# Two slices of the first half's experts between units of self-attention, gate products on GpSimd there

### Which function is being tuned?

```python
x = x + xattn(layernorm(x), ctx)          # 16 heads of 8, 6404 keys
x = x + causal_attention(layernorm(x))    # 16 heads of 8
nx2 = layernorm(x)
gates = dense top-2 softmax of nx2 @ gate_W
for e in range(8):
    h = gelu(nx2 @ fc1[e].T + b1[e])      # 512 wide
    moe += (h @ fc2[e].T + b2[e]) * gates[:, e]
return x + moe
```

### What does the change do?

`SLICES = 2` groups of eight chunks (experts 0 and 1, then 2 and 3, of the first half) are put into the list, one after unit 4, one after unit 5. They may start only once the first half's post stages are done, and the modelled spacing of these is shortened; `order2()` also models TensorE at 2.4 GHz. In a slice GpSimd multiplies by the gates, which ScalarE has copied from PSUM to SBUF; the slice's sum is copied to `YT`. The loop after the last unit does the remaining 48 chunks, with the second half's post stages in its first 13; the first half's output is finished inside the loop (`EARLY_OUT`) and no longer after it.

```diff
-POST_AT = (1, 4, 7, 11, 14, 18, 23, 26)
+
+SLICES = 2
+PER_SLICE = 2 * FC
+SLICED = SLICES * PER_SLICE
+POST_AT = tuple(SLICED + k for k in (0, 1, 2, 6, 7, 9, 11, 12))
+EARLY_OUT = (E * FC + 3, E * FC + 5, E * FC + 6)
...
 def order2():
...
+    main = []
+    for u in range(UNITS):
+        for kt in range(kts2(u // NG) + 1):
+            main += [("score", u, (kt, t)) for t in range(PAIRS) if kt < kts2(u // NG)]
+            main += [("values", u, kt - 1)] if kt else []
+        if NG <= u < NG + SLICES:
+            main += [("moe", u - NG, l) for l in range(-1, PER_SLICE + 1)]
...
+    post = [(2000, 1400), (5000, 2900), (8000, 5400), (15000, 1400), (18000, 1700), (22000, 3600), (27500, 800),
+            (29500, 600)]
...
-    post = [(10000, 1500), (14000, 2000), (20000, 3500), (26000, 1500), (30000, 3000), (36000, 4500),
-            (42000, 800), (46000, 800)]
...
+            if w == "moe" and post_stage == len(post):
+                starts.append((max([now, scores[2], dve if (u, x) == (0, -1) else 0.0] + [gelu[u, x] + 700 if 0 <= x < PER_SLICE else 0.0]),
+                               2, main[0]))
+        if not starts:
+            now = post_start + post[post_stage][0]
+            continue
...
+        if w == "moe" and 0 <= x < PER_SLICE:
+            dve = max(dve, gelu[u, x]) + 700
+            now = max(start + pe(QH, 4) * (x + 2 < PER_SLICE), dve + HANDOVER) + pe(QH, 4)
...
+        gates = Vf[:, 2048:2048 + 2 * QH].rearrange("p (k n) -> p k n", k=2)
+        YT = Vf[:, 2048 + 2 * QH:2048 + 3 * QH]
...
             for what, u, x in ITEMS2:
+                if what == "moe" and 0 <= x < PER_SLICE:
+                    m, e = PER_SLICE * u + x, 2 * u + x // FC
+                    pool.wait_ge(S["g_copied"], e + 1)
+                    pool.wait_ge(S["h_gelu"], m + 1)
+                    if m >= 4:
+                        pool.wait_ge(S["h_used"], m - 3)
+                    pool.tensor_tensor(PRf[:, (4 + m % 4) * QH:(5 + m % 4) * QH], PRf[:, (m % 4) * QH:(m % 4 + 1) * QH],
+                                       gates[:, e % 2, :], ALU.mult).then_inc(S["h_gated"], 1)
                 if what != "score" or x[1] != PAIRS - 1:
                     continue
...
+                if what == "moe":
+                    m, e = PER_SLICE * u + x, 2 * u + (x > 0)
+                    if x < 0:
+                        act.wait_ge(S["av_done"], ABASE2[NG + u + 1])
+                    if x in (-1, 1):
+                        act.wait_ge(S["g_psum"], e + 1)
+                        if e >= 2:
+                            act.wait_ge(S["h_gated"], FC * (e - 1))
+                        act.activation(gates[:, e % 2, :], ps[:, 6, :], ACT.Copy).then_inc(S["g_copied"], 1)
+                    for k in ((m + 1, m + 2) if x < 0 else (m + 2,) if x + 2 < PER_SLICE else ()):
+                        gelu(k, 4 + k % 2)
+                    continue
...
-            for m in range(NHALF * E * FC):
+            for m in range(SLICED, NHALF * E * FC):
                 if m in POST_AT:
                     post(POST_AT.index(m), 1)
...
+                gelu(m, m % 4)
+            act.wait_ge(S["h_used"], NHALF * E * FC)
+            act.activation(XT[:, QH:], ps[:, 7, :], ACT.Copy).then_inc(S["yt_copied"], 1)
...
+                if what == "moe" and t == PER_SLICE:
+                    dve.wait_ge(S["h_used"], PER_SLICE * (u + 1))
+                    if u:
+                        dve.wait_ge(S["y_part"], u)
+                        dve.tensor_tensor(YT, YT, ps[:, ACC, :], ALU.add).then_inc(S["y_part"], 1)
+                    else:
+                        dve.tensor_copy(YT, ps[:, ACC, :]).then_inc(S["y_part"], 1)
...
-            for m in range(NHALF * E * FC):
-                if m in POST_AT:
-                    next(post1)
-                dve.wait_ge(S["h_gelu"], m + 1)
-                dve.wait_ge(S["g_psum"], m // FC + 1)
-                if m >= 4:
-                    dve.wait_ge(S["h_used"], m - 3)
-                dve.tensor_tensor(PRf[:, (4 + m % 4) * QH:(5 + m % 4) * QH],
-                                  PRf[:, (m % 4) * QH:(m % 4 + 1) * QH],
-                                  ps[:, 4 + (m // FC) % 2, :], ALU.mult).then_inc(S["h_gated"], 1)
...
+            for m in range(SLICED, NHALF * E * FC):
+                if m in POST_AT:
+                    next(post1)
+                if m == EARLY_OUT[0]:
+                    dve.wait_ge(S["h_used"], E * FC)
+                    dve.wait_ge(S["y_part"], SLICES)
+                    dve.tensor_tensor(XT[:, 0:QH], ps[:, 6, :], YT, ALU.add).then_inc(S["yt0_ready"], 1)
+                if m == EARLY_OUT[2]:
+                    half_out(0, 6)
+                dve.wait_ge(S["g_psum"], m // FC + 1)
+                gated(m, ps[:, 4 + (m // FC) % 2, :])
+            half_out(1, 1)
...
             for what, u, x in ITEMS2:
+                if what == "moe":
+                    m = PER_SLICE * u + x
+                    if x < 0:
+                        pe.wait_ge(S["moe_in"], 48)
+                        pe.wait_ge(S["exp_done"], SBASE2[NG + u + 1])
+                        gate(2 * u, 6)
+                        for k in (m + 1, m + 2):
+                            up(k, 4 + k % 2, 2)
+                    elif x < PER_SLICE:
+                        if x == 1:
+                            pe.wait_ge(S["g_copied"], 2 * u + 1)
+                            gate(2 * u + 1, 6)
+                        if x + 2 < PER_SLICE:
+                            up(m + 2, 4 + m % 2, 2)
+                        if x == 0:
+                            pe.wait_ge(S["acc_copied"], UNITS + NG + u + 1)
+                        down(m, ACC, x == 0, x == PER_SLICE - 1)
+                    continue
...
+                        if NG < u <= NG + SLICES:
+                            pe.wait_ge(S["y_part"], u - NG)
...
-            gate(0)
-            up(0)
-            up(1)
+            gate(SLICED // FC, 4 + SLICED // FC % 2)
+            for m in (SLICED, SLICED + 1):
+                up(m, m % 4, 4)
             MM = NHALF * E * FC
-            for m in range(MM):
+            for m in range(SLICED, MM):
                 if m in POST_AT and POST_AT.index(m) in POST_PORTS:
                     post(POST_PORTS.index(POST_AT.index(m)), 1)
-                half, e, c = m // (E * FC), (m // FC) % E, m % FC
...
+                if m == EARLY_OUT[1]:
+                    pe.wait_ge(S["yt0_ready"], 1)
+                    for t in range(QB):
+                        i = pe.transpose(ps[:, 6, t * P:(t + 1) * P], XT[:, t * P:(t + 1) * P], ident[:, :])
+                    i.then_inc(S["yo_psum"], 1)
...
+                if m % FC == 1 and k < NHALF * E:
+                    if k >= SLICED // FC + 2:
+                        pe.wait_ge(S["h_gated"], FC * (k - 1))
+                    gate(k, 4 + k % 2)
...
+                    up(m + 2, (m + 2) % 4, 4)
+                down(m, 6 + m // (E * FC), m == SLICED, m % (E * FC) == E * FC - 1)
+            pe.wait_ge(S["yt_copied"], 1)
```

More of the change, by code:

```diff
@@ L220 @@
 WAY_PORTS = (0, 1, 4, 5, 6)
-POST_AT = (1, 4, 7, 11, 14, 18, 23, 26)
+SLICES = 2
[3 more added lines that the diff above has]
+EARLY_OUT = (E * FC + 3, E * FC + 5, E * FC + 6)
 def order2():
     HANDOVER = 200
-    pe = lambda columns, passes=1: passes * columns / 1.8
+    pe = lambda columns, passes=1: passes * columns / 2.4
     vector = lambda columns: 65 + columns / 0.96
-    scalar = lambda columns: 50 + columns / 1.2
+    scalar = lambda columns: 67 + columns / 1.2
     side = [("rows", u, 0) for u in range(1, NG)]
@@ L239, in order2 @@
     side.append(("rows", UNITS - 1, 0))
-    main = [(w, u, x) for u in range(UNITS) for kt in range(kts2(u // NG) + 1)
-            for w, x in ([("score", (kt, t)) for t in range(PAIRS)] if kt < kts2(u // NG) else [])
-            + ([("values", kt - 1)] if kt else [])]
+    main = []
[5 more added lines that the diff above has]
+            main += [("moe", u - NG, l) for l in range(-1, PER_SLICE + 1)]
     way = [(1500, 1400), (3300, 2900), (5500, 5400), (10800, 5200), (16900, 700), (18400, 1500), (20000, 2100)]
     staging = 11500
+    post = [(2000, 1400), (5000, 2900), (8000, 5400), (15000, 1400), (18000, 1700), (22000, 3600), (27500, 800),
+            (29500, 600)]
     items, now, dve, act = [], 0.0, 0.0, 0.0
     slot, scores = [0.0, 0.0], [0.0] * 3
-    ready, exps, oa, outs = {("rows", 0): 0.0}, {}, {}, []
+    ready, exps, oa, outs, gelu = {("rows", 0): 0.0}, {}, {}, [], {}
     ready.update({("parts", u): 0.0 for u in range(NG)})
-    post = [(10000, 1500), (14000, 2000), (20000, 3500), (26000, 1500), (30000, 3000), (36000, 4500),
-            (42000, 800), (46000, 800)]
     stage = post_stage = 0
@@ L259, in order2 @@
             if post_stage in POST_PORTS:
-                now = max(now, slot[0]) + 900
+                now = max(now, slot[0]) + 500
             dve = max(dve, now) + post[post_stage][1]
@@ L268, in order2 @@
```

(126 more changed lines are left out.)

### What did one profiled run look like?

One profiled execution on the slowest core, in us unless ns is written; L12 is line 12 of the kernel. 1 busy time (PEld: TensorE's weight loads), 2 busy tenths in 40 slices (PEclk: granted clock), 3 DMA queues, 4 the chain that ended last, 5 costly groups with the idle time before them and its releaser, 6 DMA issues.

```text
span 1549.1 us, 26923 instructions
## 1 busy us (share of the span) xinstructions
PE 1428.7 (92%) x11216; PEld 578.3 (37%) x11216; DVE 1240.2 (80%) x1463; ACT 1037.6 (67%) x1842; POOL 115.4 (7%) x144
## 2 busy tenths in 40 slices
PE   4688899999999999999999999999989878888999
PEld 2344333333333333333333333333333434433333
DVE  4899999999999999999999999995444657723433
ACT  1110588888888888888888888887868434553333
POOL 8000500000000000000000003000100210000000
PEclk8665699999999999999999999999999667877999
DMA  8251500000040000012000000000300150000000
GB/s 286 85 176 59 111 1 1 8 1 1 1 93 1 1 8 1 1 36 58 2 1 8 1 1 3 1 1 1 94 16 1 55 163 1 1 1 0 1 1 14
DMA packets 24861, 50.42 MB, mean 33 GB/s; under 512 B 3972, under 2 KB 8716, under 8 KB 24100
## 3 DMA queue, kind: packets, MB, share of 16 engines
q1 hardware_dynamic: 24036, 47.40, 10.6%
q10 hardware_dynamic: 704, 1.31, 0.3%
HBM read 28.77 MB, written 19.93 MB: 31 GB/s over the span
## 4 chain that ended last, share of the span: by engine, by line
DVE 53%; PE 40%; DMA 3%; ACT 2%; issue 2%; SPq 0%; POOL 0%; ACTq 0%; POOLq 0%; DVEq 0%
DVE PM L1006 48%; PE ps L1231 9%; PE ps L1196 6%; PE ps L1588 4%; PE ps L1557 4%; PE ps L1185 3%; PE ps L1546 3%; PE ps L1533 3%; PE ps L1209 2%; PE ps L1505 1%; ACT PR L704 1%; DVE PM L1130 1%; PE ps L1252 1%; PE ps L1317 1%; DMA K<-k2parts 1%
## 5 line engine op out<-in xcount | busy, mean ns | idle before, releaser
L1006 DVE TENSOR_REDUCE PM<-ps 128x2 f32<-128x1024 f32 (+1 forms) x832 | 971.1, 1183 | 35.2 <-PE ps L1185 29.7
L704 ACT ACTIVATE PR<-ps 128x512 f32<-128x512 f32 (+3 forms) x1592 | 841.2, 583 | 202.2 <-PE ps L1196 94.7
L1185 PE MATMUL ps<-KS,QU 64*128 64x512 f32 (+1 forms) x1664 | 573.4, 467 | 37.2 <-DVE PM L1006 26.6
L1196 PE MATMUL ps<-QU,KS 64*128 64x512 f32 x1400 | 512.8, 446 | 0.0
L1231 PE MATMUL ps<-PR,Vf 128*32 128x256 f32 (+1 forms) x6000 | 504.2, 407 | 0.6 <-ACT PR L761 0.6
L1196 PEld LDWEIGHTS ps<-QU,KS 64*128 64x128 f32 x1400 | 211.5, 186 | 288.9 <-ACT PR L704 272.4
L1185 PEld LDWEIGHTS ps<-KS,QU 64*128 64x128 f32 x1664 | 233.8, 195 | 80.8 <-DVE PM L1006 48.5
L1231 PEld LDWEIGHTS ps<-PR,Vf 128*32 128x32 f32 x6000 | 120.0, 108 | 258.0 <-issue 139.3
L761 ACT ACTIVATE PR<-ps 128x1024 f32<-128x1024 f32 x100 | 96.4, 1023 | 23.1 <-PE ps L1209 21.4
L822 ACT ACTIVATE PR<-ps,b1c 128x512 f32<-128x512 f32 x64 | 43.9, 687 | 90.5 <-PE ps L1557 89.4
L1130 DVE TENSOR_REDUCE PM<-ps 128x2 f32<-128x1024 f32 (+3 forms) x64 | 63.6, 1022 | 28.0 <-PE ps L1505 14.9
(11 more groups left out here) (166 smaller groups left out, 709.5 us busy)
## 6 DMA issues: line engine op xcount, KB each, us to landing
kparts<-K SPq DMA_DIRECT2D x24, 512.0 KB, 4.3
KS<-kparts SPq DMA_DIRECT2D x6, 1601.0 KB, 14.5
ctxT<-in_ctxT SPq DMA_DIRECT2D x12, 256.0 KB, 5.5
KS<-kparts SPq DMA_DIRECT2D x24, 128.0 KB, 4.1
q2parts<-flat SPq DMA_DIRECT2D x4, 512.0 KB, 3.3
k2parts<-flat SPq DMA_DIRECT2D x4, 512.0 KB, 5.3
Q<-q2parts SPq DMA_DIRECT2D x4, 512.0 KB, 8.2
K<-k2parts SPq DMA_DIRECT2D x4, 512.0 KB, 8.8
```

Of the source, the lines that this page charges most:

```text
L704: act.activation(dst, src, ACT.Exp).then_inc(S["exp_done"], 1)
L1006: dve.tensor_reduce(PM[:, 2 * t:2 * t + 2, qb, i], ps[:, bank:bank + 2, 0:cwidth(i)], AX.X, ALU.max)\
L1185: return pe.matmul(ps[:, use_bank(n) + r, 0:cwidth(i)], QU[row, u % 3, t, qb * P:(qb + 1) * P], keys[g % 2][row, t, i * CW:i * CW + cwidth ...
L1196: pe.matmul(ps[:, score_bank(n), :], keys[(u // NHALF) % 2][row, t, kt * P:(kt + 1) * P], QU[row, u % 3, t, :], start=True, stop=True, til ...
```

### How long did it take before?

| | before |
|---|---|
| median of 3 runs | 1542.15 us |
| profiled execution | 1550.82 us, span 1549.1 us, mean granted TensorE clock 0.911 |
| TensorE / VectorE / ScalarE / GpSimd busy | 92% / 80% / 67% / 7% |
| second half's units and their maxima | about 1275 to 1404 us of the span |
| expert chunks | from 1405 us to the end |

### Faster or slower?

The kernel now needs 1.7% more time.

The changed kernel took 1571.29 us (median of 4 runs, 1563.69 to 1578.13) against 1546.63 us (median of 4; the first three gave 1542.15): ratio 1.0171, 95% interval 1.0131 to 1.0211. It is slower by about 25 us. The profiled execution of after (1563.69 us, span 1562.0) was the fastest of its four and that of before (1550.82) lay above its median, so this pair of traces shows 13 of the 25 us; single runs of one kernel differ by 10 to 20 us here, with the mean granted clock (0.894 at 1578.13 us, 0.906 at 1563.69).

The account below looks back on a forecast made before the run. TensorE was taken to bound the expert loop at full clock, and nothing to be full in units 4 to 7. The terms -29 - 1 + 37 + 4 - 16 gave -5 us, that is 1537 us, range 1519 to 1556 us.

Parts of the forecast that it names:

- 29 us out of the loop: Expert loop, paced by TensorE at full clock: taking 16 chunks of about 1.81 us out saves 29 us.
- 1 us out of the tail: Tail after the loop: about 1 us saved, since the first half's output no longer waits for the last chunk.
- The squeezed post of the second half stalls the loop about as before: Loop: the second half's post, squeezed into 13 chunks, should stall TensorE about as long as before; no term in the sum.
- 37 us for two slices, 14.5 for the chunks and 4 for filling and draining each: TensorE's in-order list: two slices of 8 chunks, each 14.5 us plus 4 us filling and draining, add 37 us.
- 4 us of waiting for post: Ahead of the first slice: post must end first and, even shortened, should cost some 4 us of waiting.
- 16 us taken back by maxima running in the slices at full clock: Slices: later units' maxima are reduced meanwhile and TensorE gets the full clock, using part of the slack; 16 us back.
- slack that the forecast read from busy time times clock in units 4 to 7: Units 4 to 7: nothing full; TensorE's busy time times clock 30 of 40 us, later 9 of 20.
- GpSimd does not bind: Slices: GpSimd's product, even at twice the 637 ns of its 512-column operation, stays under a chunk's 1.81 us.

### Why was the prediction wrong?

The forecast was 1537 us, a gain of 5 us; the kernel took 1571 us and lost 25. **The main cause is that a slice (eight expert chunks as one block between two units of attention) puts its whole length into a serial list.** TensorE paces the expert chunks in the loop (20.00 us busy of 20.00) and paces them in a slice too, at 1.72 us a chunk, so nothing is saved by the move; and no score, exponential or product with the values of attention runs meanwhile. With the order of the kernel before, and slices in which no row maxima stand (bare slices), 13.6 us were lost for two slices (1558.57 against 1545.01 us): in the traces each adds about 19 us, returns 13.5 in the loop and 1.5 to 1.7 in the unit behind it. On the changed kernel's own list the slices cost the same, 14 us (1571.29 against 1557.23 us without them). **The second cause is the list's new constants**, the modelled times by which `order2()` makes the order: without any slice they cost about 9 us over the kernel before (1557.23 us, ratio 1.0061, 95% interval 1.0019 to 1.0103), and with the old constants the same kernel stood at 1545.01 us (ratio 0.9992, interval 0.9960 to 1.0024). That 14 and 9 add up to about 25 is no proof, since both are taken from the same kernel without slices; the proof for the slices is that they cost 13.6 us on the old order as well.

- *29 us out of the loop, 1 us out of the tail.* The first is right: the loop fell by 29.2 us in the traces (145.1 to 115.9). Of the second nothing was seen: the early output without slices and with the old order gave 1545.01 us, ratio 0.9992.
- *The squeezed post of the second half stalls the loop about as before.* Right: length less chunks at 1.81 us is 29.3 us before (145.1 less 64 of them) and 29.0 us after (115.9 less 48).
- *37 us for two slices, 14.5 for the chunks and 4 for filling and draining each.* Right for slices without maxima. The first slice took 23.5 us from the copy of its gates to its last product with them, since 16 maxima were put into it; the second added 17.9 us, near the estimate. The bare ones added about 19 us, 5 more than their eight chunks: two changes of ScalarE's function table at 1.28 us stand in each, and behind the last Gelu come the product, `down`, and the scores before the first exponential.
- *4 us of waiting for post.* Too little for this list: 12.3 us ahead of the first slice (post itself ended 4.8 us after unit 4, the rest were maxima placed there) and 8.5 us from its last product to the next exponential, in which maxima and the last `down` ran. But when both conditions that made the list hold the slice back were removed, the time stayed at 1571.52 us: the break between units 4 and 5 fell by 6.5 us, and unit 5 rose by 5.9. The waits were where work stood, and taking them out there gained nothing.
- *16 us taken back by maxima running in the slices at full clock.* This is the step that failed. The forecast looked at the reduction of the maxima on VectorE, but TensorE has to make the scores for them, and in a slice TensorE is the engine that is full: it was busy for all 24.3 us of the first slice, 0.73 us of the chunk that was measured went to matmuls for maxima, and a chunk took 2.65 us with them against 1.72 without. By the last two figures, for 8 chunks, the maxima lengthened the slice by an estimated 7 us. Nor was time freed later that can be counted on. Unit 7 took 29.8 us at a granted clock of 0.50 before and after. Unit 6, bare of maxima, took 24.4 us at 0.74 in the changed kernel's trace but 29.6 us at 0.52 to 0.55 in three others, where it was no better than unit 7; with eight maxima between its scores it took 23.5 us at 1.00 in the kernel without slices. Bare slices gave back 3.2 us in the units behind them, not 16. The slack that the forecast read from busy time times clock in units 4 to 7 was used by maxima that stand between the scores; the slices stand between the units.
- *The list's new constants.* The forecast gave them no term, and that is its second failure. Without slices, the new constants alone put unit 5's last four maxima behind unit 4, and unit 5 began 16.6 us after it instead of 3.5. By the lists that `order2()` gives, the closer spacing of the first half's post stages does this; no run timed that spacing by itself.
- *GpSimd does not bind.* Right as to GpSimd: its product took 1.27 us, the double of 637 ns that the forecast allowed, and under a chunk's 1.72. That it helped was not foreseen: with the products on VectorE the kernel took 1590.77 us, because each of them stood behind two maxima in VectorE's order and a chunk took 4.1 us. The Trainium skill, GPSIMD Engine Reference, section "When to use GPSIMD", gives elementwise arithmetic on a tile to VectorE, about twice as fast on two inputs. The ratio agrees here (1.27 to 0.68 us), the choice does not: with the slower engine, which was free, the kernel was 19 us faster.

What stays open: in which stage the runs of one kernel spread. They differ by 10 to 20 us, with the mean granted clock. The traced run of the kernel without slices on the old order (1550.48 us) lay 5.5 us over its median, that with bare slices (1558.54 us) at its median, and so the traces show by stages only 8 of the 13.6 us that bare slices cost.

### What carries over to other kernels?

Work moved out of a stage that TensorE paces gains nothing when it is put as a block between two serial units of another stage: it costs its full length there, plus filling and draining. Low busy time times clock is no free capacity for such a block. Whether it pays to put the chunks one by one between the scores, as the maxima are, no run tried. Before a reduction is called free, count the matmuls that feed it. When a schedule is generated from a cost model, run its new constants alone: here they cost 9 to 12 of the 25 us, and a trace of the full change does not set them apart from the rest.

### What did the runs show of the hardware?

- Less work between the scores did not reliably make a unit faster. With eight maxima in it unit 6 took 23.5 us at a granted clock of 1.00. With none it took 29.6 us at 0.52 to 0.55 in three traces and 24.4 us at 0.74 in a fourth, a change of ScalarE's function table (1.28 us) included. In unit 7 at 0.50 TensorE shows 26.5 us busy of 29.8 and ScalarE 14.9. Unit 6 with maxima (no slices) and without (slices one unit later):

```profile
1360.00:1383.50 23.50, 18.43 (x149) 7.86 (x148) 12.27 (x18) 15.66 (x36) 2.55 (x4) 1.00 0.00 0
1383.20:1412.80 29.60, 25.85 (x96) 8.04 (x96) 0.18 (x1) 16.12 (x35) 2.54 (x4) 0.52 0.00 1
```

- The same list of unit 4 took 34.5 us in one trace (granted clock 0.85), 39.7 and 39.8 us in two (0.70), 42.2 us in one (0.60) and 44.1 us in one (0.54). The first and the last:

```profile
1270.00:1304.50 34.50, 27.33 (x194) 14.17 (x194) 28.47 (x86) 15.81 (x35) 2.56 (x4) 0.85 0.00 1
1273.40:1317.50 44.10, 39.32 (x204) 18.07 (x202) 30.15 (x88) 16.02 (x36) 2.54 (x4) 0.54 0.00 1
```

- GpSimd's 128x512 product of two float32 inputs took 1.27 us beside VectorE's reductions (the row maxima, read from PSUM), as steady (1.26 to 1.28 us) in the slice with maxima as in the one without.
